# Moving the second layer's mask from a TensorE matmul into a fused VectorE pass, with new instruction lists and PSUM banks

### Which function is being tuned?

```python
e = jnp.einsum('whqd,whkd->whqk', q, k)
e = jnp.where(e >= 0, e, ALPHA * e)                          # ALPHA = 0.2
attn = jax.nn.softmax(jnp.where(adj[:, None] > 0, e, NEG), axis=-1)   # NEG = -9e15
h = jnp.einsum('whqk,whkd->whqd', attn, v)
out = _layernorm(h, g1, b1)
out = jnp.concatenate([out, features], axis=-1) @ Wffn.T
out = _layernorm(out, g2, b2)
return out + features
```

### What was edited?

The mask matmul is gone from the second layer's scores. The leaky step writes its result back into the scores' place in PSUM. One VectorE instruction for each quarter (128x256) then adds the mask, multiplies by -1, writes to SBUF and keeps the row's minimum; the exponential takes a scale of -1. A small VectorE copy stands ahead of the four. The order of steps in every engine's list is new, as are the banks of all steps. The pairs' `exp_rows` steps stand elsewhere relative to the GELUs: the list of ScalarE had pair 0 and 1 ahead of them and 2 and 3 behind, and now has pair 0 ahead and 1, 2, 3 behind.

```diff
-        B_AO, B_ADEN, B_Q, B_K, B_WO, B_X1T, B_RV, B_HN = 2, 6, 7, 6, 1, 4, 4, 2
-        B_DN, B_N1T, B_FFN, B_AMT, B_X2T, B_LQ, B_LK, B_LV = 1, 1, 3, 4, 1, 4, 7, 7
+        B_AO, B_ADEN, B_Q, B_K, B_WO, B_X1T, B_RV, B_HN = 5, 1, 2, 5, 7, 0, 6, 7
+        B_N1T, B_DN, B_FFN, B_AMT, B_X2T, B_LQ, B_LK, B_LV = 7, 6, 4, 1, 5, 6, 3, 0
         B_X = 0
-        B_V, B_UP = (5, 7), (4, 6, 1, 5)
-        B_RR, B_TN, B_AR, B_AC = (0, 2, 1, 0), (0, 1, 1, 3), (3, 1, 2, 3), (2, 3, 2, 0)
+        B_V, B_UP = (6, 1), (1, 3, 0, 7)
+        B_RR, B_TN, B_AR, B_AC = (1, 0, 3, 2), (1, 2, 1, 3), (0, 1, 2, 0), (0, 1, 0, 3)
...
                     for t in range(NT):
                         last = nc.scalar.activation(leaky_s[:, p % SLOTS, k, t], leaky_s[:, p % SLOTS, k, t], ACT.Exp,
-                                                    bias=low_r[:, p, k, t:t + 1],
+                                                    scale=-1.0, bias=low_r[:, p, k, t:t + 1],
                                                     accum_out=den_r[:, t, k * GH + p:k * GH + p + 1])
...
             def leaky(p, b):
 
-                return nc.vector.tensor_tensor(leaky_s[:, p % SLOTS], pair[b][:], leaky_s[:, p % SLOTS], ALU.max)
-
-            def lowest_row(p):
-
-                return nc.vector.tensor_reduce(low_r[:, p], leaky_s[:, p % SLOTS], AX.X, ALU.max, negate=True)
+                return nc.vector.tensor_tensor(pair[b][:], pair[b][:], leaky_s[:, p % SLOTS], ALU.max)
+
+            def lowest_row(p, b):
+
+                nc.vector.tensor_copy(carrier[:, 2 + p:3 + p], carrier[:, 1:2])
+                for k in range(2):
+                    for t in range(NT):
+                        last = nc.vector.tensor_tensor_reduce(leaky_s[:, p % SLOTS, k, t], pair[b][:, k, t], off_q[:, t],
+                                                              op0=ALU.add, op1=ALU.min, scale=-1.0, scalar=FAR,
+                                                              accum_out=low_r[:, p, k, t:t + 1])
+                return last
...
-            def masked_rows(p, b):
+            def second_rows(p, b):
 
                 for k, h in enumerate((p, p + GH)):
                     for t in range(NT):
-                        mm(pair[b][:, k, t], stack_r[:, 0, slot(h), t * P:(t + 1) * P], stack_r[:, 1, slot(h), :],
-                           start=t == 0, stop=False, skip_group_check=True)
-                    last = mm(pair[b][:, k], identb[:], off_q[:], start=False, stop=True, skip_group_check=True)
+                        last = mm(pair[b][:, k, t], stack_r[:, 0, slot(h), t * P:(t + 1) * P], stack_r[:, 1, slot(h), :],
+                                  start=t == 0, stop=True, skip_group_check=True)
                 return last
```

More of the change, by code:

```diff
@@ L490, in body @@
                     make_rstd(LN_O, g0)
+                if g2 is not None:
+                    pool.wait_ge(ln_mv[LN_A].sem, ln_mv[LN_A].at(g2))
+                    make_rstd(LN_A, g2)
+                    pool.wait_ge(act_hi_done.sem, act_hi_done.at(g2, 1))
+                    low(act_lo[:, 0], act[:, 0], act_hi[:, 0]).then_inc(act_split.sem, 1)
+                    pool.wait_ge(act_hi_done.sem, act_hi_done.at(g2, 2))
+                    low(act_lo[:, 1], act[:, 1], act_hi[:, 1]).then_inc(act_split.sem, 1)
+                    pool.wait_ge(act_hi_done.sem, act_hi_done.at(g2, 3))
+                    low(act_lo[:, 2], act[:, 2], act_hi[:, 2]).then_inc(act_split.sem, 1)
+                    pool.wait_ge(act_hi_done.sem, act_hi_done.at(g2))
+                    low(act_lo[:, 0], act[:, 0], act_hi[:, 0]).then_inc(act_split.sem, 1)
+                if g1 is not None:
+                    if ran(g1, 1):
+                        pool.wait_ge(ln_done[LN_O].sem, ln_done[LN_O].at(g1 - 1))
+                    pool.wait_ge(ln_done[LN_M].sem, ln_done[LN_M].at(g1))
+                    residual().then_inc(x2k_done.sem, 1)
+                if g2 is not None:
+                    pool.wait_ge(ln_mv[LN_M].sem, ln_mv[LN_M].at(g2))
+                    make_rstd(LN_M, g2)
             turns(pool, body)
@@ L597, in body @@
                 if g1 is not None:
-                    act_e.wait_ge(x2t_mm.sem, x2t_mm.at(g1))
-                    copy(x2t_hi[:], bank(B_X2T)).then_inc(x2t_hi_done.sem, 1)
+                    act_e.wait_ge(rq_mm.sem, rq_mm.at(g1, 1))
+                    copy(qk_hi[:, 0], bank(B_LQ)).then_inc(rqk_hi_done.sem, 1)
                 if g2 is not None:
@@ L602, in body @@
                     exp_cols(2, B_AC[2]).then_inc(probs_a.sem, 1)
+                if g1 is not None:
+                    act_e.wait_ge(rq_mm.sem, rq_mm.at(g1))
+                    copy(qk_hi[:, 1], bank(B_LK)).then_inc(rqk_hi_done.sem, 1)
+                if g2 is not None:
                     act_e.wait_ge(sta_mm.sem, sta_mm.at(g2))
                     exp_cols(3, B_AC[3]).then_inc(probs_a.sem, 1)
[L605 to L612, removed]
                 if g1 is not None:
@@ L634, in body @@
                     copy(v_a[:, 0], bank(B_V[0])).then_inc(v_done.sem, 1)
+                    if ran(g3, 2):
+                        act_e.wait_ge(stacked_r[2].sem, stacked_r[2].at(g3 - 2))
+                        act_e.wait_ge(stacked_r[3].sem, stacked_r[3].at(g3 - 2))
+                    act_e.wait_ge(q_mm.sem, q_mm.at(g3, 1))
+                    biased(0, B_Q, bq_c).then_inc(qk_hi_done.sem, 1)
+                    act_e.wait_ge(q_mm.sem, q_mm.at(g3))
+                    biased(1, B_K, bk_c).then_inc(qk_hi_done.sem, 1)
+                    act_e.wait_ge(v_mm.sem, v_mm.at(g3))
+                    copy(v_a[:, 1], bank(B_V[1])).then_inc(v_done.sem, 1)
+                if g1 is not None:
+                    act_e.wait_ge(sr_mm.sem, sr_mm.at(g1, 3))
+                    low(2, B_RR[2]).then_inc(low_done.sem, 1)
+                if g2 is not None:
+                    act_e.wait_ge(x1t_mm.sem, x1t_mm.at(g2))
+                    copy(x1t_hi[:], bank(B_X1T)).then_inc(x1t_hi_done.sem, 1)
                 if g1 is not None:
@@ new lines, in body @@
+                    gelu(0, B_UP[0]).then_inc(act_done.sem, 1)
+                if g1 is not None:
+                    act_e.wait_ge(sr_mm.sem, sr_mm.at(g1))
+                    low(3, B_RR[3]).then_inc(low_done.sem, 1)
+                if g2 is not None:
+                    act_e.wait_ge(up_mm.sem, up_mm.at(g2, 2))
+                    gelu(1, B_UP[1]).then_inc(act_done.sem, 1)
+                    act_e.wait_ge(up_mm.sem, up_mm.at(g2, 3))
+                    gelu(2, B_UP[2]).then_inc(act_done.sem, 1)
+                    act_e.wait_ge(act_split.sem, act_split.at(g2, 1))
+                    act_e.wait_ge(up_mm.sem, up_mm.at(g2))
+                    gelu(3, B_UP[3]).then_inc(act_done.sem, 1)
@@ new lines, in body @@
+                if g1 is not None:
+                    act_e.wait_ge(low_r_done.sem, low_r_done.at(g1, 2))
+                    exp_rows(1).then_inc(exp_r_done.sem, 1)
+                    act_e.wait_ge(low_r_done.sem, low_r_done.at(g1, 3))
+                    exp_rows(2).then_inc(exp_r_done.sem, 1)
+                    act_e.wait_ge(low_r_done.sem, low_r_done.at(g1))
+                    exp_rows(3).then_inc(exp_r_done.sem, 1)
+                    act_e.wait_ge(turned_mm.sem, turned_mm.at(g1, 2))
+                    copy(probs[:, :, 1], pair[B_TN[1]][:]).then_inc(probs_r.sem, 1)
+                    act_e.wait_ge(turned_mm.sem, turned_mm.at(g1, 3))
+                    copy(probs[:, :, 2], pair[B_TN[2]][:]).then_inc(probs_r.sem, 1)
+                    act_e.wait_ge(turned_mm.sem, turned_mm.at(g1))
+                    copy(probs[:, :, 3], pair[B_TN[3]][:]).then_inc(probs_r.sem, 1)
+                    act_e.wait_ge(pvr_mm.sem, pvr_mm.at(g1))
+                    copy(att[:], bank(B_RV)).then_inc(att_r_done.sem, 1)
@@ L649, in _ @@
+                if g2 is not None:
+                    act_e.wait_ge(x2t_mm.sem, x2t_mm.at(g2))
+                    copy(x2t_hi[:], bank(B_X2T)).then_inc(x2t_hi_done.sem, 1)
             turns(act_e, body, other_weights)
@@ L932, in body @@
                 if g1 is not None:
-                    dve.wait_ge(leaky_done.sem, leaky_done.at(g1))
-                    lowest_row(3).then_inc(low_r_done.sem, 1)
+                    dve.wait_ge(low_done.sem, low_done.at(g1))
+                    leaky(3, B_RR[3]).then_inc(leaky_done.sem, 1)
                 if g2 is not None:
@@ L961, in body @@
                         weights(n_pieces - 4, n_pieces - 1)
+                if g2 is not None:
+                    dve.wait_ge(down_mm.sem, down_mm.at(g2))
+                    nc.vector.tensor_tensor(res[:], bank(B_DN), x1[:], ALU.add).then_inc(res_m_done.sem, 1)
+                    dve.wait_ge(res_m_done.sem, res_m_done.at(g2))
+                    statistics(LN_M, res, g2)
+                if g3 is not None:
                     dve.wait_ge(amt_mm.sem, amt_mm.at(g3))
                     shift(bank(B_AMT)[0:H, 0, :], shift_a, g3, ashift_hi, ashift)
```

(14 more changed lines are left out.)

375 lines of the change are left out of this document (148 added, 227 removed).

### What did one profiled run look like?

How to read it: one execution, slowest core, us unless ns; L and a number is a source line. 1 busy time by engine, 2 the same in 40 slices (tenths; PEclk the granted TensorE clock), 3 DMA queues, 4 the chain that set the end, 5 groups by cost and what they waited for, 6 DMA issues and landing times.

```text
span 3190.8 us, 76499 instructions
## 1 busy us (share of the span) xinstructions
PE 3103.2 (97%) x28139; PEld 2715.8 (85%) x28328; DVE 2604.6 (82%) x4896; ACT 2056.7 (64%) x4303; POOL 1432.6 (45%) x1549
## 2 busy tenths in 40 slices
PE   5999999999999999999999999999999999999996
PEld 4888888888888888888888888888888888888885
DVE  4788888888888888888888888888888888888884
ACT  2565766766766766766766766766766766666664
POOL 1445445445445445445445445445344444444441
PEclk8999999999999999999999999999999999999997
DMA  4343344344334334434434434433433433433431
GB/s 111 84 101 93 89 94 97 89 92 98 91 89 98 94 86 98 96 83 98 99 81 98 102 79 97 105 79 94 107 79 92 110 79 89 112 80 89 107 81 31
DMA packets 218074, 292.76 MB, mean 92 GB/s; under 512 B 31796, under 2 KB 119479, under 8 KB 218039
## 3 DMA queue, kind: packets, MB, share of 16 engines
q1 hardware_dynamic: 218038, 292.30, 39.0%
HBM read 73.02 MB, written 16.78 MB: 28 GB/s over the span
## 4 chain that ended last, share of the span: by engine, by line
PE 90%; ACT 3%; issue 3%; DVE 2%; SPq 1%; DMA 1%; POOL 0%; POOLq 0%; DVEq 0%; ACTq 0%
PE pair L994 50%; PE pair L1024 15%; PE pair L1048 7%; PE pair L1038 6%; PE pair L1103 4%; PE pair L1112 2%; PE pair L1040 2%; ACT probs L561 2%; PE pair L1012 2%; SPq L299 1%; PE pair L999 1%; PE pair L1119 0%; ACT leaky_s L540 0%; DMA stack_a<-qk 0%; DMA probs<-in_w 0%
## 5 line engine op out<-in xcount | busy, mean ns | idle before, releaser
L418 POOL TENSOR_TENSOR act_r_lo<-act,act_r_hi 128x512 fp32r<-128x512 f32 x256 | 335.3, 1319 | 741.6 <-DVE act_r_hi L931 537.5
L540 ACT ACTIVATE leaky_s<-leaky_s,low_r 128x256 f32<-128x256 f32 x1024 | 506.1, 499 | 2.7 <-DVE low_r L794 2.0
L424 POOL TENSOR_TENSOR probs<-probs,rel 128x512 f32<-128x512 f32 x256 | 293.4, 1168 | 207.0 <-ACT probs L561 119.8
L561 ACT ACTIVATE probs<-pair 128x1024 f32<-128x1024 f32 x256 | 256.8, 1029 | 189.9 <-PE pair L1112 189.9
L798 DVE TENSOR_REDUCE mx_a<-pair 128x4 f32<-128x1024 f32 x256 | 307.7, 1223 | 78.1 <-PE pair L1103 78.0
L534 ACT ACTIVATE leaky_s<-pair 128x1024 f32<-128x1024 f32 x256 | 262.6, 1026 | 158.7 <-PE pair L1040 158.7
L790 DVE TENSOR_TENSOR leaky_s<-pair,leaky_s 128x1024 f32<-128x1024 f32 x256 | 312.4, 1220 | 37.8 <-ACT leaky_s L534 37.5
L794 DVE TENSOR_REDUCE low_r<-leaky_s 128x4 f32<-128x1024 f32 x256 | 310.8, 1214 | 2.2
L530 ACT ACTIVATE probs<-pair 128x1024 f32<-128x1024 f32 x256 | 261.8, 1023 | 65.1 <-PE pair L1048 60.9
L424 POOL TENSOR_TENSOR leaky_s<-probs,rel 128x512 f32<-128x512 f32 x256 | 291.0, 1173 | 0.2 <-ACT probs L561 0.2
L1048 PE MATMUL pair<-ident,leaky_s 128*128 128x128 f32 x2048 | 269.7, 275 | 6.7 <-ACT leaky_s L540 5.8
(11 more groups left out here) (193 smaller groups left out, 8839.7 us busy)
## 6 DMA issues: line engine op xcount, KB each, us to landing
stack_a<-qk SPq DMA_DIRECT2D x768, 128.0 KB, 2.5
stack_r<-qk SPq DMA_DIRECT2D x768, 128.0 KB, 2.4
xt<-in_xT SPq DMA_DIRECT2D x64, 256.0 KB, 3.4
adj_a<-in_adjT SPq DMA_DIRECT2D x64, 256.0 KB, 3.0
xn<-in_x SPq DMA_DIRECT2D x64, 256.0 KB, 3.2
adj_q<-in_adj SPq DMA_DIRECT2D x64, 256.0 KB, 2.9
out<-n SPq DMA_DIRECT2D x64, 256.0 KB, 2.8
probs<-in_w SPq DMA_DIRECT2D x4, 512.0 KB, 4.6
```

Of the source, the lines that this page charges most:

```text
L418: return nc.gpsimd.tensor_tensor(dst, src, hi, ALU.subtract)
L424: last = nc.gpsimd.tensor_tensor(masked_p[g][:, h], probs[:, g, h], rel1[:], ALU.mult)
L540: last = nc.scalar.activation(leaky_s[:, p % SLOTS, k, t], leaky_s[:, p % SLOTS, k, t], ACT.Exp, bias=low_r[:, p, k, t:t + 1], accum_out=d ...
L561: return nc.scalar.activation(probs[:, g, 2 * q:2 * q + 2], pair[b][:], ACT.Exp, scale=SCALE)
```

### How fast was the old version?

| | before |
|---|---|
| times of three executions, us | 3191.37, 3199.16, 3201.94 (median 3199.16) |
| span of the profiled execution, us (the shortest time is the closest to it) | 3190.8 |
| TensorE matmul busy | 3103.2 us, 97%, 28139 instructions recorded |
| VectorE busy | 2604.6 us, 82%, 4896 instructions |
| ScalarE busy | 2056.7 us, 64%, 4303 instructions |
| GpSimd busy | 1432.6 us, 45%, 1549 instructions |
| chain of waits that ended last | TensorE 90%, ScalarE 3%, issue 3%, VectorE 2% |
| row maximum of the second layer (VectorE, 128x1024) | 256 times, 1214 ns each |
| mask matmul (TensorE, 128x512 bf16) | 323 of 512 recorded, 394 ns each with their pipelined ends |

### Faster or slower?

The edit saved 1.4% of the run time.

The changed kernel takes 3152.39 us (median of 4 runs, 3150.64 to 3153.95) against 3197.72 us of the kernel before beside it (3191.37 to 3201.94): ratio 0.9861, 95% interval 0.9847 to 0.9875, so 1.4% or 45 us faster. The forecast was 3114 us with a range of 3082 to 3190: the direction and the range hold, and the time lies 38 us above the likeliest case.

The account below looks back on a forecast made before the run. TensorE was taken to bound the kernel: 3199 us, less 105 for the mask matmuls, plus 20 of stalls, gave about 3114 us, with 3082 to 3190 for 8 cases in 10.

Parts of the forecast that it names:

- TensorE bounded the kernel: In a 48 us stretch, about one graph, TensorE is busy 47.83 us at full clock and VectorE 40.23.
- the mask lay on it: Second layer's scores: dropping eight 512-column mask matmuls takes 1.3 to 1.8 us per graph from TensorE, about 85 to 115 us.
- The stalls that come back: Third score pair to turned maxima: TensorE and VectorE about 17 us each, barely fitting; 0.2 to 0.5 us stalls per graph.
- The price of the fused pass on VectorE: Second layer's mask: 1.9 to 2.3 us per pair replaces a 1.21 us reduction, adding 3 to 4.4 us per graph.
- The leaky step costs the same: Leaky step writing PSUM instead of SBUF: assumed the same price, with ScalarE's work unchanged.
- banks are held longer: Banks are held until the fused pass ends, about 2 us longer, which the new lists and banks must absorb.
- The way to the other side: Fused pass near 0.7 us instead of 0.45: VectorE about 48 us plus waits, kernel about 3310 us; chance of slower 0.16.

### Why was the prediction right, and where it was 38 us off?

- **That TensorE bounded the kernel and that the mask lay on it: right.** Before, TensorE was busy 47.83 of 48 us. In the graph read after, of 47.46 us, it works 46.0 and waits 1.5; before it was about 47.8 and 0.2. The eight mask matmuls of 512 columns were thus worth 1.8 us per graph, and a score pair with and without its two masks, 1.03 against 0.56 us in the same lists, gives 1.9: 115 to 120 us in all, at or just above the upper end of the forecast's 85 to 115 us (the sum used 105).
- **The stalls that come back: the step that was off.** The forecast allowed 0.2 to 0.5 us per graph, 20 us in all, from adding up one stretch: TensorE's and VectorE's work from the third score pair to the turned maxima, about 17 us each. The end of that stretch held; VectorE's last maximum ends at 1616.52 and TensorE comes to it at 1617.65 without waiting. Its head did not, for what VectorE has to do before. From the end of the first layer's output projection VectorE needs 5.1 us for the residual sum, the layer norm that makes x1 and the low part of q, and TensorE has only 3.9 us of work beside it. TensorE therefore waits 1.1 us in every graph ahead of the transpose of x1 (71.1 us in the trace) and 0.4 us behind it, 1.5 us per graph in place of the 0.2 of before: 1.3 us or 83 us more, in place of 20. This is the main cause of the outcome: some 1.85 us of TensorE work per graph taken away and 1.3 us of waiting come back, so 0.54 us were left in the graph read and 41 us over the whole loop. The stalls alone would have put the forecast 63 us too low; the mask, worth 10 to 15 us more than the sum used, took a part of that back, and the range, up to 3190 us, was wide enough for the rest.
- **What shows it.** An unused VectorE copy of 0.41 us put behind the residual sum made the kernel 17.5 us slower than the same copy where VectorE waits for ScalarE (3170.2 against 3152.7 us), and TensorE's wait for x1 grew by 17.6 us. With the mask matmul back in the new lists the wait is still there, 40.7 us in all, so it comes from the order, not from the fused pass alone; that kernel took 3233.4 us.
- **The price of the fused pass on VectorE: too high in the forecast.** It said 1.9 to 2.3 us for a pair of heads; the four passes and the copy take 1.44 us from start to start (417 ns each, 0.34 us apart), 0.3 us more than the reduction. VectorE grew by 2.2 us per graph on the page (141.6 us over 64), not by 3 to 4.4, although 1.7 us of a step slowed by GpSimd, which the forecast did not have, are in it (1344 against 475 ns). With that slowdown undone by one more wait of GpSimd the wait for x1 stayed at 70.6 us, and the kernel grew by 84 us, just TensorE's new wait for GpSimd (84.1 us): the slow step cost nothing here. The leaky step costs the same, as the forecast assumed: 1222 ns writing PSUM, 1220 writing SBUF.
- **That banks are held longer and that the lists must absorb it: right, and larger than it sounded.** The fused pass in the old lists took 3696.6 us, 16% more than before, with 448 us of waiting for banks. The masks left out of the old lists, with nothing in their place, brought only 18 us (3177.4 us), since 0.8 us per graph of waiting for the attention's low part appeared at once, and 0.4 us of the turning's weight loads for VectorE's leaky step; some 0.4 us more is not traced. Neither half of the change gives the gain by itself.
- **The way to the other side, a fused pass near 0.7 us: did not happen.** It took 0.417.

The remaining wait was not removed. Moving one layer norm's centring earlier gave 3144.0 us, ratio 0.9837 (0.9821 to 0.9854) against 0.9861 (0.9847 to 0.9875) of the changed kernel, 8 us at most and with intervals that overlap; five other orders gave 3149 to 3382 us. With the output projection 1.4 us earlier the wait for x1 was gone, but waits for GpSimd's low part of the attention output (39.2 us) and for the low part of x1 (25.3 us) stood in its place, and the kernel took 3148.8 us: two chains just below were about as long. Whether another choice of banks would free the stretch stays open.

### What carries over to other kernels?

When work leaves an engine that is 99.6% busy, the gain can be the distance to the next loop through the other engines and not the work, as here, 45 us of some 120: add up the second engine's list between each pair of events that tie it to the first, over the whole period, and look for the stretch in which it is the longer of the two (here 5.1 us against 3.9 behind the output projection). Price a step by where it stands: here 0.41 us of VectorE cost 17.5 us or nothing. And a fused step that reads PSUM twice holds its bank through both; the old order that gave the bank back early can then lose far more (500 us) than the fusion saves (81 us in the new lists).

### What did the runs show of the hardware that was not expected?

- Four fused add-and-minimum passes over 128x256 with the accumulator read behind each start 0.34 us apart at 417 ns each; each 82 ns read of the accumulator starts together with the next pass (1637.92 and on in the trace after), so no time of its own shows.
- The head layer norm's rescale took 1344 ns on average beside GpSimd's masking and 477 ns ahead of it; GpSimd's own masking of the second half's tiles took 1248 ns in the changed kernel, 1173 before and 1158 with the wait put back.
- Behind waits of 1.95 us TensorE's granted clock was 0.50 for 3.2 us in one place and stayed at 1.00 in another; waits of 1.0 us in every graph left it at 1.00.
